# A message-passing layer on one Trainium2 core: one scalar sum and one direction part for a whole group of 1024 edges, with their sums by destination last

## The chip, the cores and the metric

The kernel runs on one core of one Trainium2 chip. The metric is device time in microseconds (us) of one execution of the whole program; lower is better.

## The reference, cut to what matters

The program computes two graph layers on 12,500 nodes with 32 features and 200,000 edges whose destinations are sorted. The change lies in the first one (layer 0), a message from every edge to its destination node:

```python
h = jnp.maximum(_layernorm(x, axis=-1), 0.0)
R = jax.nn.relu(abs_distances[:, None] @ w1 + b1) @ w2 + b2     # 384 numbers per edge
Y = spherical_harmonics(rel_vec)                                 # of the edge's direction
Fj = features[src]                                               # 32 features of the source node
...
acc = acc + _NORM[i] * jnp.einsum('euv,ef,evi,ofi->euo', Rb[..., k], Yf, Fb, C)
...
out = out.at[dst].add(msg)
```

`R` gives each edge six 8 x 8 blocks. An output has 8 scalars and 8 vectors. One of the terms of the vectors is a scalar per channel (8 scalars `coef`, each a sum of 16 products) times the edge's direction: this is the direction part. Layer 1 (three graph convolutions) is not touched.

## The kernel before

Layer 0 goes over 196 groups of 1024 edges, four to a turn of a loop. A group is 8 tiles of 128 edges, one edge to a partition; tiles 0 to 3 are its first half (`h` = 0), tiles 4 to 7 its second. Each engine has its own program, written out by hand in order, and the engines wait for each other on semaphores. For a group `u`:

- **POOL** fetches the source rows: 8 indirect DMAs (`gathers`, L787), one for each tile. Before each it may wait for the indices, for a free buffer of rows (four buffers, freed by ACT's last copy of the group four before, `rows_copied`), and before the first and the fifth for the landing of the four that went out two lots before.
- **ACT** waits for the group's rows, copies them into the layouts that DVE wants (L885 to L892, the last of which sets `rows_copied`), makes the one-hot matrix of destinations (L855, L862), and the hidden layer of the edge weights (L878).
- **PE** computes `R` into PSUM (`radial_pair`, L1927 and L1930, four of them per group, each for two tiles; PSUM holds one half at a time, so a pair waits until DVE has read the pair two before it), sums the messages by destination with the one-hot matrix (`sum_half`, L1945, fp32, each matmul runs as two), and turns the sums (`turn_nodes`, L1959).
- **DVE** multiplies `R` with the features (`products`, L1355 for the scalar parts of four tiles, L1364 twice for the vector parts), sums the scalar summands (`scalar_sums`, L1373), makes the direction part (`direction_part`, L1380), makes the next group's features (`feature_parts` L1331, which waits for `rows_copied`; `feature_along` L1336; `feature_cross` L1343), reduces the sums of the group before (`window_sums`, L1389), and adds them to the accumulator (`window_add`, L1401, twice).

A message lies in `msg` as 264 columns of products in two parts of 8 summands each (parts 0 and 1 of `window_part`) and a tail of 33 columns (part 2), which holds the direction part. `sum_half` used all three parts of a half and waited for that half's direction part (`msg_ready`). `products` of a half waits for `half_summed`, the end of the sums that still read this half of `msg` for the group before.

Of the kernel before, what the change touches and what calls it, by code (L numbers as in the profile page):

```python
# [27 lines left out]
P = 128  # L28
# [3 lines left out]
MUL = 8  # L32
# [4 lines left out]
TPG = 8  # L37
# [7 lines left out]
SW = 64  # L45
# [11 lines left out]
SEG0 = 16 * MUL  # L57
TAIL0 = SEG0 + 16 * OUTS
MSGW = TAIL0 + OUTS
SUMW = 8 * OUTS  # L60
# [69 lines left out]
ALU = mybir.AluOpType  # L130
ACT = mybir.ActivationFunctionType
X = mybir.AxisListType.X


def gnn_kernel(nc, x, src, dst, edge_attr, edge_weight, w1, b1, w2, b2,
               W1, B1, W2, B2, W3, B3, out):
    ctx = ExitStack()
    with ctx:
# [20 lines left out]
        direction = arena[:, 0:NG * TPG * 5].rearrange("p (t c) -> p t c", c=5)  # L159
# [3 lines left out]
        scratch = sb("scratch", [P, 2 * NB * F])  # L163

        msg = scratch[:, 0:2 * 4 * MSGW].rearrange("p (h t c) -> p h t c", h=2, t=4)
        coef = scratch[:, 2 * 4 * MSGW:2 * 4 * MSGW + 2 * 4 * MUL].rearrange("p (h t u) -> p h t u", h=2, t=4)

        lnA = scratch[:, 0:NB * F].rearrange("p (b f) -> p b f", f=F)

# [291 lines left out]
        def when(sems, step, event, each=1, before=0):  # L461


            n = len(sems)
            return sems[event % n], step.times(step.groups * each // n, before * (UNROLL * each // n) + event // n + 1)
# [655 lines left out]
        def _(dve):  # L1121
            v = nc.vector
# [244 lines left out]
                        featV[:, s, 4 * h + t:4 * h + t + 2, :, :].rearrange("p t i s -> p (t i) s").unsqueeze(2)  # L1367
                        .to_broadcast([P, 6, MUL, 16]), ALU.mult).then_inc(prods_done[2 * h + q], 1)

            def scalar_sums(step, u, h):  # L1370

                dve.wait_ge(*when(scalar_prods, step, 2 * u + h, each=2))
                v.tensor_reduce(coef[:, h, :, :], msg[:, h, :, 0:SEG0].rearrange("p t (u s) -> p t u s", s=16),  # L1373
                                X, ALU.add).then_inc(scalars_ready[h], 1)

            def direction_part(step, u, h):

                dve.wait_ge(*when(scalars_ready, step, 2 * u + h, each=2))
                term = msg[:, h, :, TAIL0 + MUL + 1:MSGW].rearrange("p t (i u) -> p t i u", i=3)
                v.tensor_tensor(term, coef[:, h, :, :].unsqueeze(2).to_broadcast([P, 4, 3, MUL]),  # L1380
                                direction[:, bass.ds(step.tile(u) + 4 * h, 4), 0:3].unsqueeze(3)
                                .to_broadcast([P, 4, 3, MUL]),
                                ALU.mult).then_inc(msg_ready[h], 1)

            def window_sums(step, u):

# [5 lines left out]
            def window_add(step, u, w, start, first):  # L1392

                if w == 0:
                    dve.wait_ge(*when(nodes_turned, step, u))
                    if not (first and u == 0):
                        dve.wait_ge(*when(added, step, u - 1))
                else:
                    dve.wait_ge(*when(first_added, step, u))
                window = bass.ds(start, SW)  # L1400
                v.tensor_tensor(accT[0:F + 1, window], accT[0:F + 1, window], psT[0:F + 1, w * SW:(w + 1) * SW],  # L1401
                                ALU.add).then_inc((added if w else first_added)[u % (UNROLL if w else 2)], 1)
# [9 lines left out]
            def layer0(step, first, last):  # L1412
                for u in range(UNROLL):
                    before = not (first and u == 0)
                    after = not (last and u == UNROLL - 1)
                    products(step, u, 0, first)
                    if u == 0:
                        late_start = load_registers(late_starts, step, 0, N - 1, 2)
                        n_far = load_registers(further_0, step, 0, NB)
                    scalar_sums(step, u, 0)  # L1420
                    if before:
                        window_sums(step, u - 1)
                    direction_part(step, u, 0)
                    if after:
                        feature_parts(step, u + 1)
                    products(step, u, 1, first)
                    scalar_sums(step, u, 1)
                    if before:
                        if first and u == 1:
                            dve.wait_ge(acc_cleared, 1)  # L1430
                        window_add(step, u - 1, 0, late_start[2 * u], first)
                    if after:
                        feature_along(step, u + 1)
                    direction_part(step, u, 1)
                    if before:
                        window_add(step, u - 1, 1, late_start[2 * u + 1], first)
                    far_windows(0, step, u, n_far[u])
                    if after:
                        feature_cross(step, u + 1)
# [434 lines left out]
        def _(pe):  # L1874
# [10 lines left out]
            def window_part(there, h, t, part):  # L1885

                slots = there.rearrange("p (o s) -> p o s", s=8)
                terms = msg[:, h, t, SEG0:TAIL0].rearrange("p (o s) -> p o s", s=16)
                if part == 2:
                    return slots[:, :, 0], msg[:, h, t, TAIL0:MSGW]  # L1890
                return slots, terms[:, :, 8 * part:8 * part + 8]
# [40 lines left out]
                last.then_inc(radial_ready[q], 1)  # L1932

            def sum_half(step, u, h, first):
                pe.wait_ge(*when(msg_ready, step, 2 * u + h, each=2))
                if h == 0:
                    pe.wait_ge(*when(onehot_ready, step, u))
                    if not (first and u < 2):
                        pe.wait_ge(*when(nodes_ready, step, u - 2))
                for q in range(2):  # L1940
                    for part in range(3):
                        for w in range(2):
                            t = 2 * q + w
                            there, taken_from = window_part(sums[w * SW:(w + 1) * SW, u % 2, 0:SUMW], h, t, part)
                            last = nc.tensor.matmul(there, onehot[:, u % 2, 4 * h + t, 0:SW], taken_from,  # L1945
                                                    start=(h + q + part == 0), stop=(h == 1 and q == 1 and part == 2),
                                                    tile_position=(0, w * SW))
                last.then_inc(half_summed[h], 1)

            def turn_nodes(step, u, first):  # L1950

# [9 lines left out]
            def layer0(step, first, last):  # L1961
                for u in range(UNROLL):
                    radial_pair(step, u, 2)
                    if u == 0:
                        n_far = load_further(further_0, step, 0)
                    radial_pair(step, u, 3)
                    sum_half(step, u, 0, first)
                    if not (first and u == 0):
                        turn_nodes(step, u - 1, first)
                    if not (last and u == UNROLL - 1):  # L1970
                        radial_pair(step, u + 1, 0)
                        radial_pair(step, u + 1, 1)
                    sum_half(step, u, 1, first)
                    far_windows(0, n_far[u])

            pe.wait_ge(made, 9)
# [309 lines left out]
```

## Time and profile before

| | |
|---|---|
| time, median of 3 runs | 4982.21 us (4981.18 to 4983.14) |
| the profiled execution's own time | 4991.02 us |
| its span, first to last instruction | 4989.0 us |
| granted TensorE clock, mean over the span | 0.863 |
| layer 0: first and last gather issued at | 33.86 us and 2050.02 us |
| busy in 1000 to 1500 us: PE, DVE, ACT, POOL | 422.68, 448.20, 269.39, 373.91 us |

The profiled execution took 8.81 us more than the median of the timed runs; durations below come from it. Busy time of an engine counts its instructions, not the time in which it prepares the next one: for POOL, which issues DMAs by software, the pause between two gathers stands as idle time that "issue" ended.

### The profile page before, as it was taken

What the parts mean: (1) busy time and instruction counts of PE and PEld (TensorE: products, weight loads), DVE (VectorE), ACT (ScalarE), POOL (GpSimd) and SP (SyncE); (2) the same over time, 40 slices, a digit from 0 to 9 for tenths busy, and PEclk for the clock granted to TensorE, in tenths of its full rate; (3) what the DMA queues carried; (4) which work ended last, traced back from release to release, by engine and by line L of the source; (5) the groups of instructions that cost most, each with busy time, mean ns of one, the idle gap of its engine ahead of it and who ended that gap; (6) DMA issues with size and microseconds to landing.
All of it is one profiled execution on the core that took longest, in us unless ns stands there. A gap on an engine that the chain in (4) does not pass through costs nothing.

```text
span 4989.0 us, 171458 instructions
## 1 busy us (share of the span) xinstructions
PE 4016.5 (81%) x62463; PEld 3038.9 (61%) x62464; DVE 3548.9 (71%) x8077; ACT 2699.6 (54%) x6550; POOL 3528.8 (71%) x3660
## 2 busy tenths in 40 slices
PE   4888888888888888656666666999999999777676
PEld 2555555555555555445555555888888888455554
DVE  8988988888889988867777777344444444666566
ACT  4555555555555555477777775554555544544343
POOL 6777777777777777377777775677777774577775
PEclk9999999999999999755555556999999999777776
DMA  3111111111111111433333333333333332455444
GB/s 97 39 39 40 39 38 40 39 38 39 38 41 39 39 39 41 47 81 90 90 92 89 90 89 105 110 105 99 107 107 105 106 105 80 141 145 144 141 142 114
DMA packets 494910, 400.38 MB, mean 80 GB/s; under 512 B 269575, under 2 KB 454828, under 8 KB 493537
## 3 DMA queue, kind: packets, MB, share of 16 engines
q10 hardware_dynamic: 146996, 207.67, 12.3%
q0 software_dynamic: 115712, 109.02, 11.7%
q1 hardware_dynamic: 231536, 74.48, 6.9%
q8 instruction: 459, 7.52, 0.6%
q14 instruction: 207, 1.70, 0.1%
HBM read 375.52 MB, written 15.29 MB: 78 GB/s over the span
## 4 chain that ended last, share of the span: by engine, by line
POOL 36%; DMA 26%; issue 25%; PE 9%; DVE 2%; POOLq 1%; ACT 1%; DVEq 0%; SPq 0%; ACTq 0%
POOL rows L787 36%; DMA rows<-table,idx 25%; PE radial L2070 3%; PE sums L2156 1%; PE psX L2085 1%; PE psT L2085 1%; DMA scratch<-places_d 1%; PE radial L2212 1%; DMA table<-arena 0%; POOLq L765 0%; PE psT L2088 0%; PE radial L2225 0%; POOLq L782 0%; PE radial L2011 0%; DMA xn<-in_x 0%
## 5 line engine op out<-in xcount | busy, mean ns | idle before, releaser
L787 POOL DMA_INDIRECT rows<-table,idx x3616 | 3502.3, 969 | 1337.7 <-issue 1142.3
L2070 PE MATMUL radial<-arena,shared 128*32 128x96 bf16 (+1 forms) x31200 | 910.4, 263 | 184.2 <-DVE shared L1616 67.7
L1945 PEld LDWEIGHTS sums<-scratch,onehot 128*64 128x64 f32 x9408 | 794.3, 137 | 398.2 <-DVE scratch L1380 217.5
L1945 PE MATMUL sums<-scratch,onehot 128*64 128x264 f32 (+1 forms) x9408 | 930.9, 342 | 59.2 <-DVE scratch L1380 22.3
L2070 PEld LDWEIGHTS radial<-arena,shared 128*32 128x32 bf16 (+1 forms) x31200 | 653.1, 114 | 320.5 <-issue 81.7
L1012 ACT CAST scratch<-radial 128x480 bf16<-128x480 f32 x860 | 476.5, 554 | 482.9 <-PE radial L2070 472.3
L1364 DVE TENSOR_TENSOR scratch<-radial,shared 128x768 f32<-128x768 f32 x784 | 709.3, 946 | 0.0
L1930 PE MATMUL radial<-shared 64*128 64x384 f32 x3136 | 653.1, 493 | 0.0
L855 ACT ACTIVATE dist<-iota,rel 128x64 f32<-128x64 f32 (+1 forms) x2368 | 619.2, 343 | 41.0 <-issue 27.1
L885 ACT COPY shared<-rows 128x192 f32<-128x192 f32 x196 | 88.9, 453 | 875.8 <-DMA rows<-table,idx 870.2
L1616 DVE TENSOR_SCALAR shared<-scratch,line 128x640 bf16<-128x640 bf16 (+1 forms) x906 | 418.8, 462 | 181.1 <-PE radial L2070 98.1
L2156 PE MATMUL sums<-onehot,rows 128*128 128x80 f32 (+1 forms) x2844 | 328.5, 276 | 224.0 <-DMA rows<-table,idx 204.0
L1355 DVE TENSOR_TENSOR scratch<-radial,shared 128x1024 f32<-128x1024 f32 x392 | 476.6, 1216 | 30.8 <-issue 16.5
L1927 PE MATMUL radial<-shared 64*128 64x384 bf16 x1568 | 268.8, 333 | 272.2 <-DVE scratch L1364 225.5
L1769 DVE TENSOR_TENSOR accT<-accT,sums 96x80 f32 (+1 forms) x256 | 60.3, 235 | 568.5 <-PE sums L2156 564.0
L2156 PEld LDWEIGHTS sums<-onehot,rows 128*128 128x128 f32 (+1 forms) x2844 | 294.3, 187 | 272.0 <-issue 269.4
L1008 ACT COPY scratch<-radial 128x384 f32<-128x384 f32 x350 | 167.7, 479 | 412.7 <-PE radial L2070 403.0
L1927 PEld LDWEIGHTS radial<-shared 64*128 64x128 bf16 x1568 | 81.3, 93 | 496.3 <-issue 232.2
L1642 DVE TENSOR_TENSOR shared<-iota,shared 128x480 f32<-128x480 f32 x350 | 230.2, 658 | 190.1 <-PE psT L2085 108.2
L1645 DVE TENSOR_TENSOR shared<-radial,shared 128x480 bf16<-128x480 bf16 x860 | 342.4, 400 | 25.9 <-issue 16.0
L1930 PEld LDWEIGHTS radial<-shared 64*128 64x128 f32 x3136 | 291.5, 193 | 6.6 <-issue 6.4
L990 ACT ACTIVATE shared<-scratch,line 128x640 bf16<-128x640 bf16 x304 | 252.1, 829 | 59.5 <-DMA scratch<-places_d 47.8
(236 smaller groups left out, 5462.2 us busy)
## 6 DMA issues: line engine op xcount, KB each, us to landing
scratch<-places_d ACTq DMA_DIRECT2D x242, 800.0 KB
rows<-table,idx POOLq DMA_INDIRECT x3616
shared<-in_edge_weight SPq DMA_DIRECT2D x390, 128.0 KB
idx<-in_src SPq DMA_DIRECT2D x451, 4.0 KB
table<-arena SPq DMA_DIRECT2D x24, 256.0 KB, 2.8
table<-arena SPq DMA_DIRECT2D x2, 1176.0 KB, 10.6
accT<-in_edge_attr SPq DMA_DIRECT2D x2, 1152.0 KB
table<-arena SPq DMA_DIRECT2D x24, 96.0 KB, 2.0
```

The costliest lines, as they stand in the source:

```text
L787: (pool.indirect_dma_start(rows_3[:, r, j, :] if n in (1, 3) else rows[:, r, j, 0:WIDTH[n]], None, tables[n], bass.IndirectOffsetOnAxis(ap ...
L855: ins = nc.scalar.activation(dist[:, j, 0:span], iota[:, 0:span], ACT.Abs, scale=-1.0, bias=rel[:, bass.ds(step.tile(u) + j, 1)])
L1012: nc.scalar.copy(taken[n][:, h, :, :], radial[0][:, h, 0:KC * F3].rearrange("p (t f) -> p t f", f=F3)).then_inc(bucket_copied, 1)
L1355: v.tensor_tensor(msg[:, h, :, 0:2 * SEG0].rearrange("p t (m s) -> p t m s", s=16), radial_all[:, :, 0:256].rearrange("p t (m s) -> p t m ...
L1364: v.tensor_tensor(msg[:, h, t:t + 2, SEG0 + 16 * (MUL + 1):TAIL0].rearrange("p t (n s) -> p t n s", s=16), radial[q][:, :, 256:384].unsque ...
L1616: v.tensor_scalar(from_src[n][:, k % 2, :, :, :], places[v_ % 2][:, :, c * KC * CAP:(c + 1) * KC * CAP].rearrange("p i (t r) -> p i t r", ...
L1645: v.tensor_tensor(by_twos(to_dst[n][:, k % 2, :, :]), row_pairs(iota1_ps, KC), in_pairs(dst_pair[:, v_ % 2, c * KC:(c + 1) * KC, :], BWIN) ...
L1927: nc.tensor.matmul(radial[q % 2][:, k, 0:RDIM], ones_h[half, :], bias_rows[half, :], start=True, stop=False, tile_position=(k * HID0, 0))
L1930: last = nc.tensor.matmul(radial[q % 2][:, k, 0:RDIM], hid[half, u % 2, q, :], w2n[half, 0, :], start=False, stop=True, tile_position=(k * ...
L1945: last = nc.tensor.matmul(there, onehot[:, u % 2, 4 * h + t, 0:SW], taken_from, start=(h + q + part == 0), stop=(h == 1 and q == 1 and par ...
L2070: last = nc.tensor.matmul(d, from_src[n][:, h, i, t, :], table_of(n, s), start=True, stop=True, tile_position=(0, 32 * i))
L2156: mm = nc.tensor.matmul(sums[0:w, u % 2, 0:CWIN], far_rows[j], (onehot if n == 2 else onehot_3)[0:counts[j], u % 2, j, 0:CWIN], start=(j = ...
```

## The change

The two scalar sums of a group (one per half, 128 x 512 to 128 x 32) become one of 128 x 1024 to 128 x 64 after the second half's products, and the two direction parts become one of 128 x 192. On PE, `sum_half` no longer waits for the direction part but for the half's products; it sums parts 0 and 1 alone (8 matmuls instead of 12), and a new function, `sum_tails`, sums the 8 tiles' tails (8 matmuls of 33 columns) at the group's end, after the direction part. `half_summed[1]` is set there now.

```diff
-            def scalar_sums(step, u, h):
-                dve.wait_ge(*when(scalar_prods, step, 2 * u + h, each=2))
-                v.tensor_reduce(coef[:, h, :, :], msg[:, h, :, 0:SEG0].rearrange("p t (u s) -> p t u s", s=16),
-                                X, ALU.add).then_inc(scalars_ready[h], 1)
...
+            def scalar_sums(step, u):
+                for h in range(2):
+                    dve.wait_ge(*when(scalar_prods, step, 2 * u + h, each=2))
+                v.tensor_reduce(coef, msg_tiles[:, :, 0:SEG0].rearrange("p t (u s) -> p t u s", s=16),
+                                X, ALU.add).then_inc(scalars_ready[u % 2], 1)
+            def direction_part(step, u):
+                dve.wait_ge(*when(scalars_ready, step, u))
+                term = msg_tiles[:, :, TAIL0 + MUL + 1:MSGW].rearrange("p t (i u) -> p t i u", i=3)
+                v.tensor_tensor(term, coef.unsqueeze(2).to_broadcast([P, TPG, 3, MUL]),
...
                     products(step, u, 0, first)
...
-                    scalar_sums(step, u, 0)
                     if before:
                         window_sums(step, u - 1)
-                    direction_part(step, u, 0)
                     if after:
                         feature_parts(step, u + 1)
                     products(step, u, 1, first)
-                    scalar_sums(step, u, 1)
+                    scalar_sums(step, u)
                     if before:
...
                         window_add(step, u - 1, 0, late_start[2 * u], first)
+                    direction_part(step, u)
                     if after:
                         feature_along(step, u + 1)
-                    direction_part(step, u, 1)
                     if before:
                         window_add(step, u - 1, 1, late_start[2 * u + 1], first)
...
             def sum_half(step, u, h, first):
-                pe.wait_ge(*when(msg_ready, step, 2 * u + h, each=2))
+                for q in range(2):
+                    pe.wait_ge(*when(prods_done, step, 4 * u + 2 * h + q, each=4))
+                pe.wait_ge(*when(scalar_prods, step, 2 * u + h, each=2))
...
-                    for part in range(3):
+                    for part in range(2):
...
+            def sum_tails(step, u):
+                pe.wait_ge(*when(msg_ready, step, u))
+                for t in range(0, TPG, 2):
+                    for w in range(2):
+                        there, taken_from = window_part(sums[w * SW:(w + 1) * SW, u % 2, 0:SUMW], t // 4, t % 4 + w, 2)
+                        last = nc.tensor.matmul(there, onehot[:, u % 2, t + w, 0:SW], taken_from, start=False,
+                                                stop=(t == TPG - 2), tile_position=(0, w * SW))
+                last.then_inc(half_summed[1], 1)
...
                     sum_half(step, u, 1, first)
+                    sum_tails(step, u)
```

The next two listings are DVE's rows of one group in the middle of a turn, from the vector products of its first half to its last direction part: before, then with the change (line numbers of the changed kernel are 1 or 2 higher; an ISA row sets a register).

```order
L1364 TENSOR_TENSOR scratch<-radial,shared 128x2x384 x2
L1373 TENSOR_REDUCE scratch<-scratch 128x32
L1389 TENSOR_REDUCE nodes<-sums 128x33
L1380 TENSOR_TENSOR scratch<-scratch,arena 128x4x24
L1331 TENSOR_TENSOR shared<-arena,rows 128x576
L1355 TENSOR_TENSOR scratch<-radial,shared 128x4x256
L1364 TENSOR_TENSOR scratch<-radial,shared 128x2x384 x2
L1373 TENSOR_REDUCE scratch<-scratch 128x32
L1401 ISA
L1401 TENSOR_TENSOR accT<-accT,psT 33x64
L1336 TENSOR_REDUCE shared<-shared 128x8x8
L1380 TENSOR_TENSOR scratch<-scratch,arena 128x4x24
```

```order
L1365 TENSOR_TENSOR scratch<-radial,shared 128x2x384 x2
L1391 TENSOR_REDUCE nodes<-sums 128x33
L1332 TENSOR_TENSOR shared<-arena,rows 128x576
L1356 TENSOR_TENSOR scratch<-radial,shared 128x4x256
L1365 TENSOR_TENSOR scratch<-radial,shared 128x2x384 x2
L1375 TENSOR_REDUCE scratch<-scratch 128x64
L1403 ISA
L1403 TENSOR_TENSOR accT<-accT,psT 33x64
L1382 TENSOR_TENSOR scratch<-scratch,arena 128x8x24
L1337 TENSOR_REDUCE shared<-shared 128x8x8
```

Between the two halves' products only the reduction of the group before (L1389, now L1391) and the next group's features (L1331, now L1332) are left; the scalar sum and the direction part, twice the size, stand behind the second half's products, and the direction part has moved ahead of `feature_along`.

The next two are PE's rows of the group's second half, with the semaphores that each waits for: the last two radial pairs (for the next group), then the sums; before, then with the change.

```order
L1927 MATMUL radial<-shared 128x384 [waits prods_done2,hid_ready0]
L1927 MATMUL radial<-shared 128x384
L1930 MATMUL radial<-shared 128x384 x2
L1927 MATMUL radial<-shared 128x384 [waits prods_done3]
L1927 MATMUL radial<-shared 128x384
L1930 MATMUL radial<-shared 128x384 x2
L1945 MATMUL sums<-scratch,onehot 64x264 [waits msg_ready1]
L1945 MATMUL sums<-scratch,onehot 64x264 x3
L1945 MATMUL sums<-scratch,onehot 64x33 x2
L1945 MATMUL sums<-scratch,onehot 64x264 x4
L1945 MATMUL sums<-scratch,onehot 64x33 x2
```

```order
L1927 MATMUL radial<-shared 128x384 [waits prods_done2,hid_ready0]
L1927 MATMUL radial<-shared 128x384
L1930 MATMUL radial<-shared 128x384 x2
L1927 MATMUL radial<-shared 128x384 [waits prods_done3]
L1927 MATMUL radial<-shared 128x384
L1930 MATMUL radial<-shared 128x384 x2
L1947 MATMUL sums<-scratch,onehot 64x264 [waits scalar_prods1,prods_done3,prods_done2]
L1947 MATMUL sums<-scratch,onehot 64x264 x7
L1958 MATMUL sums<-scratch,onehot 64x33 [waits msg_ready1]
L1958 MATMUL sums<-scratch,onehot 64x33 x7
```

The wide sums now follow the radial pairs without a wait of their own for the direction part, which only the eight narrow sums of the whole group wait for. ACT, POOL and SP have the same rows in both programs.

## Rows read from the trace of the kernel before

**Rows 1.** The page, busy time of each engine, and two engines' 40 slices.
```profile
PE 4016.5 (81%) x62463; PEld 3038.9 (61%) x62464; DVE 3548.9 (71%) x8077; ACT 2699.6 (54%) x6550; POOL 3528.8 (71%) x3660
...
DVE  8988988888889988867777777344444444666566
...
POOL 6777777777777777377777775677777774577775
```

**Rows 2.** Busy time by stage, 1000 to 1500 us: PE, PEld, DVE, ACT, POOL, clock, DMA.
```profile
1000.00:1500.00 500.00, 422.68 (x3563) 280.23 (x3561) 448.20 (x784) 269.39 (x784) 373.91 (x392) 0.99 0.19 39
```

**Rows 3.** The chain of waits within 400 to 1900 us, by line.
```profile
by line: DMA rows<-table,idx 44.3%; POOL rows L787 30.8%; issue 23.4%; POOLq L782 0.7%; POOLq L765 0.6%; POOLq L549 0.2%; POOLq L781 0.1%
```

**Rows 4.** POOL's timeline: start, us, instruction, idle before and what ended it.
```profile
33.86 1.11 POOL L787 DMA_INDIRECT rows<-table,idx  x1 [27.96 <-DMA idx<-in_src]
...
198.08 1.54 POOL L787 DMA_INDIRECT rows<-table,idx  x1 [1.95 <-issue]
...
1001.03 0.95 POOL L787 DMA_INDIRECT rows<-table,idx  x1 [0.30 <-issue]
1002.28 0.95 POOL L787 DMA_INDIRECT rows<-table,idx  x1 [0.30 <-DMA rows<-table,idx]
...
2050.02 0.95 POOL L787 DMA_INDIRECT rows<-table,idx  x1 [0.30 <-issue]
```

**Rows 5.** Who waited for whom, 400 to 1900 us: total us, times, longest.
```profile
ACT shared L885 <- DMA rows<-table,idx: 689.1, 148, 6.8
POOL rows L787 <- issue: 289.8, 896, 2.1
...
DVE shared L1331 <- ACT shared L892: 127.0, 137, 3.2
POOL rows L787 <- DMA rows<-table,idx: 86.3, 283, 0.3
...
DVE scratch L1355 <- PE radial L1930: 9.2, 11, 1.3
```

**Rows 6.** Instruction groups of DVE, 400 to 1900 us: count, busy us, mean ns, idle before.
```profile
L1355 DVE TENSOR_TENSOR scratch<-radial,shared 128x1024 f32<-128x1024 f32 x294 | 357.5, 1216 | 22.1 <-issue 12.8 <-PE radial L1930 9.2
L1373 DVE TENSOR_REDUCE scratch<-scratch 128x32 f32<-128x512 f32 x295 | 198.7, 673 | 0.0
L1331 DVE TENSOR_TENSOR shared<-arena,rows 128x576 f32<-128x576 f32 x147 | 111.5, 758 | 127.4 <-ACT shared L892 127.0
L1380 DVE TENSOR_TENSOR scratch<-scratch,arena 128x96 f32<-128x96 f32 x295 | 71.5, 242 | 0.0
L1389 DVE TENSOR_REDUCE nodes<-sums 128x33 f32<-128x264 f32 x148 | 61.9, 418 | 0.0
...
L1343 DVE TENSOR_TENSOR shared<-shared 128x192 f32<-128x192 f32 x147 | 50.7, 345 | 0.0
```

**Rows 7.** Timeline of DVE and PE around one group's halves (columns as in 4).
```profile
1007.50 0.68 DVE L1373 TENSOR_REDUCE scratch<-scratch 128x32 f32<-128x512 f32 x1
...
1007.83 0.82 PE L1930 MATMUL radial<-shared 64*128 64x384 f32 x4
...
1008.80 2.35 PE L1945 MATMUL sums<-scratch,onehot 128*64 128x264 f32 x24
...
1010.69 1.81 DVE L1364 TENSOR_TENSOR scratch<-radial,shared 128x768 f32<-128x768 f32 x2
...
1012.73 0.81 PE L1930 MATMUL radial<-shared 64*128 64x384 f32 x4
```

**Rows 8.** Layer 0's end: the last group's sums, and what follows them.
```profile
2055.41 0.24 ACT L892 COPY shared<-rows 128x64 f32<-128x64 f32 x1
...
2055.96 0.74 DVE L1331 TENSOR_TENSOR shared<-arena,rows 128x576 f32<-128x576 f32 x1
...
2069.07 2.35 PE L1945 MATMUL sums<-scratch,onehot 128*64 128x264 f32 x24 [1.34 <-DVE scratch L1380]
...
2073.14 0.21 DVE L1401 TENSOR_TENSOR accT<-accT,psT 33x64 f32 x1 [0.55 <-DVE accT L1401]
```

More of the change, by code:

```diff
@@ L165, in gnn_kernel @@
         msg = scratch[:, 0:2 * 4 * MSGW].rearrange("p (h t c) -> p h t c", h=2, t=4)
-        coef = scratch[:, 2 * 4 * MSGW:2 * 4 * MSGW + 2 * 4 * MUL].rearrange("p (h t u) -> p h t u", h=2, t=4)
+        msg_tiles = scratch[:, 0:2 * 4 * MSGW].rearrange("p (t c) -> p t c", t=TPG)
+        coef = scratch[:, 2 * 4 * MSGW:2 * 4 * MSGW + TPG * MUL].rearrange("p (t u) -> p t u", t=TPG)
         lnA = scratch[:, 0:NB * F].rearrange("p (b f) -> p b f", f=F)
@@ L1368, in products @@
                         .to_broadcast([P, 6, MUL, 16]), ALU.mult).then_inc(prods_done[2 * h + q], 1)
-            def scalar_sums(step, u, h):
-                dve.wait_ge(*when(scalar_prods, step, 2 * u + h, each=2))
-                v.tensor_reduce(coef[:, h, :, :], msg[:, h, :, 0:SEG0].rearrange("p t (u s) -> p t u s", s=16),
-                                X, ALU.add).then_inc(scalars_ready[h], 1)
[L1376 to L1383, printed above, removed]
+            def scalar_sums(step, u):
[7 more added lines that the diff above has]
+                v.tensor_tensor(term, coef.unsqueeze(2).to_broadcast([P, TPG, 3, MUL]),
+                                direction[:, bass.ds(step.tile(u), TPG), 0:3].unsqueeze(3)
+                                .to_broadcast([P, TPG, 3, MUL]),
+                                ALU.mult).then_inc(msg_ready[u % 2], 1)
             def window_sums(step, u):
@@ L1945, in sum_half @@
                             last = nc.tensor.matmul(there, onehot[:, u % 2, 4 * h + t, 0:SW], taken_from,
-                                                    start=(h + q + part == 0), stop=(h == 1 and q == 1 and part == 2),
-                                                    tile_position=(0, w * SW))
-                last.then_inc(half_summed[h], 1)
+                                                    start=(h + q + part == 0), stop=False, tile_position=(0, w * SW))
+                if h == 0:
+                    last.then_inc(half_summed[0], 1)
+            def sum_tails(step, u):
[6 more added lines that the diff above has]
+                last.then_inc(half_summed[1], 1)
             def turn_nodes(step, u, first):
```

## The prediction, made before the changed kernel was run

> **What bounds the kernel now.** I read the page first. Over the whole span PE is busiest, and in the slices of layer 0 (the first sixteen or so) DVE stands at 8 and 9 tenths while POOL stands at 7 [rows 1]. The stage table makes that exact: in 500 us of layer 0 DVE is busy 448.20 us, 90%, and POOL 373.91 us, 75% [rows 2]. The reader should see how easily this misleads: DVE looks like the limit, and the change takes work off DVE.
>
> The second view is the chain of waits inside layer 0. It holds no DVE, PE or ACT line at all: the gathers' landing, the gathers on POOL and "issue" make up 98.5% of it [rows 3]. POOL's timeline says why. A gather is busy 0.95 us, 0.30 us pass, and the next starts: one per 1.25 us. The 0.30 us is the same whether its end is put down to "issue" or to an earlier gather's landing [rows 4], and over 1500 us no gather's idle time is put down to an engine: 289.8 us to issue, 86.3 us to landings of at most 0.3 us each [rows 5]. So POOL sends gathers out as fast as it can prepare them. Now and then a longer pause of about 2 us comes, of which one row is shown, also put down to issue [rows 4]. From the first gather to the last, 1567 steps take 2016.16 us, 1.287 us each with pauses and the start [rows 4]. In the steady part it is 392 gathers, 49 groups, in 500 us [rows 2]: 10.20 us a group.
>
> The third view is who waits for whom. Of the 10.20 us, DVE works 448.20/49 = 9.15 us and is idle 1.06 us. Most of that is one place: `feature_parts` (L1331) waits for ACT's last copy in 137 of 147 groups, 127.0 us, 0.86 us a group; and ACT, before its first copy, waits 689.1 us in 148 groups for gathered rows, 4.7 us each [rows 5]. The row group says the same from DVE's side: nothing else there has idle time, but for 22.1 us ahead of L1355 [rows 6]. The pace runs from POOL through ACT to DVE, and DVE keeps up with about a tenth to spare.
>
> The Trainium skill, page Perfetto Trace Analysis, section Identifying the Most-Contended Engine, says that the engine with the highest occupancy is the contended one and is to be optimized first. By that rule DVE is the bound here and what the change saves on DVE shortens every group; this trace does not agree, since its 90% engine waits for a 75% one. The same page's section on what "DMA-bound" means counts an issuing engine whose sequencer is full of DMA preparation as a bound of its own, and that is what the rows of POOL look like.
>
> **The change, part by part.**
>
> *Two scalar sums into one.* Removed: 2 x 673 ns. Added: one reduction of 1024 elements, which this trace does not hold. Its upper bound is the two together, 1.35 us (nothing saved). The lower comes from the slope between the reductions of 264 and 512 elements, (673 - 418)/248 = 1.03 ns an element: 673 + 512 x 1.03 = 1.20 us. The product of 1024 elements takes 1.22 us [rows 6]. I take 1.21, so 0.14 us saved.
>
> *Two direction parts into one.* Removed: 2 x 242 ns. Added: 128 x 192, as L1343 has it, 345 ns [rows 6]; at most the old 484. Saved: 0.14 us. Together DVE saves 0.27 us a group, between 0 and 0.28. Where DVE waits for ACT every group this turns into 0.27 us more waiting at the same place: worth nothing.
>
> *Less cover for the third and fourth radial pair.* Between the two halves' products DVE used to do a scalar sum, the window reduction, a direction part and `feature_parts`; now it does 0.42 + 0.76 = 1.18 us of work there [rows 6]. The pair that the second half's products wait for ends 1.04 us after the first half's products end (1013.54 against 1012.50) [rows 7]. So it is covered even with no wait in between, and `feature_parts` still waits for ACT in most groups, longer than before, since DVE comes to it earlier. Cost: 0; if the instructions overlap so that the cover shrinks by a tenth, 0 to 0.1 us, taken out of that same waiting. Without that cover it would be 1.04 us a group.
>
> *Sums moved behind the direction part.* PE's matmuls are the same in number. Counted from the start of the scalar sum (1007.50), the next group's radial pairs end at +1.15 us [rows 7]. Then 16 of the wide instructions, at 2.35/24 = 0.098 us each, run to +2.75; before, PE sat there until the direction part. DVE's scalar sum, a window add and the direction part end by about +1.8. The 16 narrow instructions start at +2.75 and end by +4.3, taking them to be as dear as the average of the old mix; they are a third of it in both orders. Who waits: `window_sums` and the next group's second products on DVE, and the next radial pair on PE. DVE reaches `window_sums` only after feature work and the next group's first products, the latter alone 1.22 + 1.81 us [rows 6, 7]: +1.8, some 0.7 for adds and features, 3.0, so about +5.5. Slack is 1.2 us. PE's next pair waits for the first vector product, about 0.9 us earlier, +4.6: slack 0.3 us, and what lateness would pass it is again caught by the wait for ACT. Cost: 0.
>
> *The one-hot matrix on ACT* waits for these sums two groups back, a group's time of slack. *POOL* waits for none of the changed steps: its buffers are freed by ACT's copies, which wait for DVE's products of two groups back.
>
> *The ends.* They aren't paced by the gathers, so here changes count once. At the end, from the last copy (2055.65) to the last window add (2073.35), DVE runs through [rows 8]. It saves there a half's scalar sum and direction part that now fall into the merged ones of the same two groups; I count the moves one by one: it may start `feature_parts` 0.26 us earlier (2055.96 to 2055.70 with a semaphore's 0.05); a half's sum and direction part of the last group leave the middle (-0.9); two merged sums and direction parts take the place of two single ones (+0.54 + 0.10, twice); and the last group's second products, with no features in between, wait for the radial pair, 1.04 less 0.42 [rows 6, 7], +0.6. Sum: +0.7 us. After the direction part PE has 16 instructions left where it had 24 in 2.35 us [rows 8]: -0.8 us. Net: about 0, with 1 us either way. At the start, POOL is held by the landing of other loads; half a microsecond may move there.
>
> **The sum.** 196 groups x 0 + 0 (+/- 1.5) us on the profiled execution's 4991.02 us. That execution stands 8.81 us above the median of the timed runs, so on the median: 4982.21 + 0 = 4982 us. About 0.2%, 10 us, is what a measurement of this kernel can tell from no change.
>
> **The rivals.**
>
> *DVE is the bound after all* (the rule of occupancy, or a loop by which POOL follows DVE that the waits don't name). Then each group gets shorter by up to 0.27 us: 196 x 0.27 = 53 us, 4929 us; half of it, where instructions already overlap, 4956. For it: 90% against 75% busy. Against it: 0.86 us of waiting for ACT per group, ACT's 4.7 us of waiting for rows, and an unbroken 1.25 us between gathers [rows 4, 5]. Chance 0.06.
>
> *A new wait outgrows the slack*, on the other side. The place is DVE's second products: they now need the radial pair with less cover, and the narrow sums of the group before. DVE's slack is 1.06 us idle plus 0.27 us saved, 1.33 us a group. Below that nothing shows; above it every 0.1 us costs 196 x 0.1 = 20 us, so 5002 us for a tenth too much, and 5233 us if the pair (1.04) and the narrow sums (16 x 0.098 = 1.57) both lay bare: (2.61 - 1.33) x 196 = 251 us. For it: PE has only 0.3 us of slack at its next pair, and DVE's waits for PE do exist, 9.2 us in 11 cases [rows 5]. Against it: each of the two steps has its own cover. Chance 0.04.
>
> *No change* is the forecast, 0.90.
>
> **How the numbers follow.** The range has to hold the ends' 1.5 us and the scatter of executions, of which the profiled one shows 8.8 us above the median: 4982 +/- 9, 4973 to 4991. It leaves out both rivals, 1 in 10. Faster by over 0.2%: 0.06; within: 0.90; slower: 0.04.
>
> **What would show it.** Right: 392 gathers in 500 us again, with 0.30 us between them; DVE's busy time per group down by about 0.2 to 0.3 us and its wait ahead of `feature_parts` up by as much; one reduction of about 1.21 us; little idle time ahead of the second products; narrow sums that end before DVE reads them. Wrong: gathers at another pace; idle time ahead of the products put down to PE that exceeds 1.3 us a group; or no wait for ACT ahead of `feature_parts`. The forecast fails if POOL's pace hangs on DVE in a way that no semaphore shows.

## The result, and the profile after

The changed kernel took 5001.71 us (median of 7 runs, 4992.65 to 5005.23) against 4983.14 us before (7 runs): ratio 1.0034, interval 1.0024 to 1.0043, 18.6 us slower. The forecast of no change was wrong, and 5001.71 lies 11 us above its range. The profiled execution of the changed kernel took 4998.16 us, span 4996.2 us.

Layer 0, the only part that the change rewrites, went as forecast. First POOL's timeline (start, us, instruction, idle before and what ended it), to be held against [rows 4]:

```profile
34.26 1.11 POOL L788 DMA_INDIRECT rows<-table,idx  x1 [28.36 <-DMA idx<-in_src]
...
1002.22 0.94 POOL L788 DMA_INDIRECT rows<-table,idx  x1 [0.30 <-issue]
...
2046.21 0.94 POOL L788 DMA_INDIRECT rows<-table,idx  x1 [0.30 <-issue]
```

The gathers go out with the same 0.30 us between them; from the first to the last it is 2011.95 us, 4.2 us less than before. Most of that is no gain of the change: in the traces of the experiments below that leave layer 0 as it was before it is 2012.7 to 2015.4 us, and in those with the change and no more work in layer 0 it is 2011.0 to 2011.4, so that the change itself can have brought 1 to 4 us, too little to tell in the times. The stage table of 1000 to 1500 us (PE, PEld, DVE, ACT, POOL, clock, DMA), against [rows 2]:

```profile
1000.00:1500.00 500.00, 418.56 (x3576) 261.67 (x3576) 447.66 (x688) 269.54 (x784) 373.82 (x393) 0.99 0.19 39
```

393 gathers instead of 392. DVE has 96 instructions fewer and is busy 0.54 us less in 49 groups, 0.01 us a group instead of the 0.27 us forecast. The waits of 400 to 1900 us, against [rows 5]:

```profile
ACT shared L886 <- DMA rows<-table,idx: 683.6, 148, 6.9
...
DVE shared L1332 <- ACT shared L893: 133.3, 146, 3.3
...
DVE scratch L1356 <- PE radial L1930: 0.9, 2, 0.5
```

DVE still waits for ACT in almost every group, 133.3/148 = 0.90 us a group against 0.86, and hardly ever for PE. So layer 0 holds no loss, and the 18.6 us lie elsewhere. First gathers cut the trace into stages: from layer 0's first gather to the first convolution's first, 2088.6 us before and 2086.2 after; from the first convolution's first gather to its last, 958.6 and 956.3; from the second's first to the third's first, 1158.5 and 1173.8; the third's, 662.1 and 658.4. All that is longer is the **second convolution, whose code the change doesn't touch**: +15.3 us in these two executions. In all they differ by 7.1 us only (4998.16 against 4991.02), since the one before stands 7.9 us above its median and was slower in the other stages.

There PE goes through a loop and comes back to its start five times, about every 126 us. PE's waits within 3130 to 4230 us (total us, times, longest), before:

```profile
PE radial L2070 <- DVE shared L1616: 6.3, 3, 2.3
PE radial L2070 <- issue: 4.6, 2, 2.4
```

and after:

```profile
PE radial L2083 <- issue: 17.7, 5, 3.7
```

These are the same five places. Before, PE stood there 10.9 us in all and three times of five DVE was the last it waited for; after, it stands 17.7 us, five times, for nothing that the profile shows. PE's timeline at the first of them, before:

```profile
3398.71 1.33 PE L2085 MATMUL psX<-scratch,shared 128*96 128x128 f32 x10
3402.36 1.30 PE L2070 MATMUL radial<-arena,shared 128*32 128x128 f32 x40 [2.31 <-DVE shared L1616]
3404.01 2.01 PE L2156 MATMUL sums<-onehot,rows 128*128 128x80 f32 x16 [0.36 <-DMA rows<-table,idx]
3405.86 1.27 PE L2085 MATMUL psX<-scratch,shared 128*96 128x128 f32 x10
```

and after:

```profile
3392.22 1.33 PE L2098 MATMUL psX<-scratch,shared 128*96 128x128 f32 x10
3397.16 1.30 PE L2083 MATMUL radial<-arena,shared 128*32 128x128 f32 x40 [3.60 <-issue]
3398.82 3.70 PE L2169 MATMUL sums<-onehot,rows 128*128 128x80 f32 x16 [0.36 <-DMA rows<-table,idx]
3402.31 2.37 PE L2098 MATMUL psX<-scratch,shared 128*96 128x128 f32 x10
```

The pause is 1.29 us longer, and then the same 16 matmuls take 3.70 us instead of 2.01. The stage table has the reason in its clock column (last but two), after:

```profile
3380.00:3392.00 12.00, 12.00 (x232) 10.63 (x225) 5.30 (x11) 6.74 (x19) 9.26 (x10) 1.00 0.23 62
3397.20:3404.00 6.80, 6.44 (x64) 6.17 (x65) 0.70 (x2) 1.75 (x6) 5.06 (x6) 0.61 0.27 67
```

and before, the same stretch behind the pause:

```profile
3402.40:3409.20 6.80, 6.44 (x114) 5.84 (x115) 1.92 (x4) 3.70 (x14) 5.28 (x6) 1.00 0.37 101
```

After the 3.60 us of idleness PE has a mean granted clock of 0.61, most of the 6.8 us at the lower of its two levels (1.2 GHz), and gets 64 matmuls done where it did 114; it had been busy for all of the 12 us from 3380 on. The first turn is the clearest case; at three of the other four the lower clock comes before the change, too, but for a shorter time. The 10 us from the second turn's radial matmuls on, before and after:

```profile
3527.88:3537.88 10.00, 10.00 (x160) 8.85 (x161) 3.06 (x7) 4.58 (x15) 7.56 (x9) 0.83 0.29 82
```

```profile
3527.21:3537.21 10.00, 9.65 (x116) 8.88 (x117) 1.91 (x4) 3.97 (x14) 7.56 (x9) 0.66 0.25 63
```

By turns the clock there is 1.00, 0.83, 1.00, 0.83 and 0.83 before, and 0.66 at all five after. From first to fifth turn a pass of PE takes (3916.22 - 3397.16)/4 = 129.8 us instead of (3906.58 - 3402.36)/4 = 126.1: 3.7 us a turn, 18.5 us for five.

What differs for PE there? The program is the same but for its place: `sum_half` waits on three semaphores where it waited on one, two more instructions in each of the twelve groups that are written out, and in the built program PE has 24 more instructions of 64 bytes ahead of the later loops. The page's list of DMA queues shows code being loaded, here before:

```profile
q8 instruction: 459, 7.52, 0.6%
```

and after:

```profile
q8 instruction: 464, 7.60, 0.6%
```

That is 7.52 MB/459 = 16,384 bytes a packet, the room of 256 such instructions, and five packets more for five turns. The trace has the packets' times, too. Queue q8 in the last microseconds ahead of the first turn's radial matmuls, before (3398 to 3402.36 us):

```profile
q8 instruction: 1, 0.02, 1.9%
```

and after (3392 to 3397.16 us):

```profile
q8 instruction: 2, 0.03, 3.6%
```

So it is at each of the five turns: one packet before, two after. Before, the one takes 1.0 to 1.5 us and ends 1.6 to 1.8 us ahead of PE's matmuls; after, the second starts while the first is under way, takes 1.8 to 2.4 us and ends 1.7 to 2.1 us ahead of them. The longer pause goes with a second packet of code at the turn.

### The profile page after: what moved, and what is told of

It reads as the page before. It is cut to its first block, busy times and chain, and to the rows that moved or that the text cites. A ratio compares the mean times of both kernels' runs of the same rounds, so it can differ in the third digit from the quotient of the medians.

```text
span 4996.2 us, 171466 instructions
## 1 busy us (share of the span) xinstructions
PE 4005.2 (80%) x62463; PEld 2971.8 (59%) x62464; DVE 3540.7 (71%) x7685; ACT 2699.3 (54%) x6550; POOL 3522.1 (70%) x3660
## 3 DMA queue, kind: packets, MB, share of 16 engines
q0 software_dynamic: 115712, 109.02, 11.7%
## 4 chain that ended last, share of the span: by engine, by line
POOL 37%; DMA 26%; issue 25%; PE 8%; DVE 2%; POOLq 1%; ACT 1%; DVEq 0%; SPq 0%; ACTq 0%
POOL rows L788 37%; DMA rows<-table,idx 25%; PE radial L2083 3%; PE sums L2169 1%; PE psX L2098 1%; PE psT L2098 1%; PE radial L2225 1%; DMA table<-arena 0%; POOLq L766 0%; POOLq L783 0%; PE radial L2238 0%; PE radial L2024 0%; DMA xn<-in_x 0%; DVE rows L1830 0%; POOLq L778 0%
## 5 line engine op out<-in xcount | busy, mean ns | idle before, releaser
L2083 PE MATMUL radial<-arena,shared 128*32 128x96 bf16 (+1 forms) x31200 | 913.0, 264 | 190.8 <-ACT shared L1000 66.5
L1947 PE MATMUL sums<-scratch,onehot 128*64 128x264 f32 x6272 | 849.1, 405 | 3.4 <-issue 2.5
L2083 PEld LDWEIGHTS radial<-arena,shared 128*32 128x32 bf16 (+1 forms) x31200 | 653.8, 114 | 328.9 <-issue 91.2
L1947 PEld LDWEIGHTS sums<-scratch,onehot 128*64 128x64 f32 x6272 | 554.2, 136 | 317.4 <-issue 225.2
```

Source lines behind the costliest of these rows:

```text
L2083: last = nc.tensor.matmul(d, from_src[n][:, h, i, t, :], table_of(n, s), start=True, stop=True, tile_position=(0, 32 * i))
```

## The experiments

**Theory A**: the place of PE's code costs the time, by the turns of the second convolution's loop. **B**: layer 0 ends at another moment, and what follows meets other work at other times. **C**: layer 0 itself is slower in runs without a profile. What these kernels add is idle work, or waits that are long satisfied.

| run | PE instructions ahead of the loop, against before | q8 packets, in all and at a turn | PE's five turns: idle us, one pass us | turns of five with the clock at 0.66 or less | ratio to before (interval) |
|---|---|---|---|---|---|
| before | 0 | 459, 1 | 10.9, 126.1 | 0 | |
| after | +24 | 464, 2 | 17.7, 129.8 | 5 | 1.0034 (1.0024 to 1.0043) |
| e1_before_pe24 | +24 | 464, 2 | 17.5, 129.5 | 4 | 1.0029 (1.0020 to 1.0039) |
| e2_after_pe32 | +56 | 466, 2 | 16.1, 129.7 | 4 | 1.0019 (1.0010 to 1.0028) |
| e3_after_pe232 | +256 | 460, 1 | 10.6, 126.7 | 1 | 1.0000 (0.9991 to 1.0009) |
| e4_after_late | +24 | 465, 2 | 16.9, 129.8 | 5 | 1.0039 (1.0026 to 1.0053) |
| e5_after_few_waits | 0 | 459, 1 | 10.6, 127.1 | 2 | 1.0000 (0.9990 to 1.0009) |
| e6_after_pe128 | +152 | 470, 1 at each of two pauses | 23.9, 132.0 | 5 | 1.0053 (1.0037 to 1.0069) |
| e9_before_pe24_behind | 0 (24 behind it) | 459, 1 | 10.8, 126.2 | 1 | 1.0000 (0.9991 to 1.0009) |
| e10_before_dve128 | 0 (DVE +128) | 459, 1 | 10.9, 127.0 | 1 | 1.0022 (1.0013 to 1.0031) |

Idle time is that of PE ahead of the loop's first radial matmuls (`L2070` before, `L2083` after), read as above; a pass is worked out from the first and the fifth turn, as above. Packets at a turn are those that start in PE's pause or within 2 us ahead of it; the clock is that of the 10 us from the turn's (last) radial matmuls behind a pause on.

**e1_before_pe24**: the kernel before, and 48 waits long satisfied (24 instructions) at PE's start.

```diff
+            for _ in range(48):
+                pe.wait_ge(made, 9)
             pe.wait_ge(made, 9)
             pe.wait_ge(meta_ready, 3)
```

> The kernel before, with 24 more PE instructions (48 waits, already satisfied, two to an instruction) at the start of PE's program, where PE waits anyway; nothing else differs. What is to be explained: after the change PE pauses 3.4 to 3.7 us at each turn of the loop of the second convolution, whose code is the same, against 2.0 to 2.4 us before. Theory A (place of the code: the change makes PE's program 24 instructions longer ahead of that loop): the pause grows to 3.4 us or more here too, with layer 0 untouched, and the time to about 4983 + 18 to 22 = 5001 to 5005 us. Theory B (time: layer 0 ends some 4 us earlier, and the turns of the later loops meet the clock's steps and the transfers otherwise): pause 2.0 to 2.4 us, 4983 us. Theory C (layer 0 itself is slower in runs without a profile): 4983 us.

Measured 4996.24 us. Without any of the change, 24 instructions that do nothing bring most of the loss (13.6 us of 18.6, less than expected; the intervals overlap), and pauses like those after the change:

```profile
PE radial L2072 <- issue: 17.5, 5, 3.7
```

**e2_after_pe32** and **e3_after_pe232**: the kernel after, with 64 and 464 such waits (32 and 232 instructions) at the same place.

> The changed kernel with 32 more PE instructions (64 satisfied waits) at the start of PE's program. Theory A: the loop of the second convolution lies elsewhere again, 56 instructions from where it was before the change; the pause falls back to 2.0 to 2.4 us and the time to 4983 less the 3.8 us that layer 0 gained, 4977 to 4984 us. Theories B and C: pause 3.4 us or more (B) and 5002 us (B and C).

> The changed kernel with 232 more PE instructions, so that every later loop of PE lies 256 instructions (16384 bytes, the size of the packets in which the profile's PE instruction queue loads) from where it lay before the change. Theory A with that load size as the period: pause 2.0 to 2.4 us, 4977 to 4984 us. Theory A without such a period: anything. Theories B and C: 5002 us.

e2: 4992.42 us, with long pauses; that a shift of 56 would be a good place was a miss. Its loss, 9.8 us, is about half of the changed kernel's at pauses nearly as long; no run shows why. e3: 4985.17 us, the loss is gone. With 24 + 232 = 256 instructions, one packet of code, the loop lies relative to the packets where it lay before, and the pauses end on DVE again:

```profile
PE radial L2085 <- DVE shared L1616: 8.1, 4, 2.2
PE radial L2085 <- issue: 2.5, 1, 2.5
```

**e4_after_late**: the kernel after, with five DVE operations of about 1.2 us at layer 0's end, so that what follows starts 4 to 5 us later at the same place of code.

```diff
+            for _ in range(5):
+                link(v.tensor_tensor(onehotX[:, :, :], same_line, same_line, ALU.is_equal))
```

> The changed kernel with five vector operations of about 1.2 us each (on an unused buffer) on DVE at the end of layer 0, where DVE waited 1.7 us: all that follows comes about 4.4 us later, about when it came before the change; PE's program is the same as in the changed kernel. Theory A: pause still 3.4 us or more, 5002 + 4 = 5006 us. Theory B: the later stages fall back into step as before, pause 2.0 to 2.4 us, about 4984 us. Theory C: 5006 us.

Measured 5004.59 us, pauses of 3.15 to 3.73 us: another moment takes nothing away (in this trace the second convolution starts 4.5 us later than after the change). B falls, and C with e3, whose layer 0 is that of after.

**e5_after_few_waits**: the kernel after, with one wait in `sum_half` instead of three (the last vector product of a half comes behind the others on DVE), so that PE's program is as long as before and nothing is padded.

```diff
-                for q in range(2):
-                    pe.wait_ge(*when(prods_done, step, 4 * u + 2 * h + q, each=4))
-                pe.wait_ge(*when(scalar_prods, step, 2 * u + h, each=2))
+                pe.wait_ge(*when(prods_done, step, 4 * u + 2 * h + 1, each=4))
```

> The changed kernel with sum_half waiting for the second vector product of its half alone: DVE finishes the other two products of the half before it, so the two waits left out order nothing more. PE's program has then just as many instructions as before the change, with nothing padded. Theory A (place of PE's code): pause at the turns of the second convolution 2.0 to 2.4 us, from its first gather to the third convolution's first 1152 to 1159 us, time 4980 to 4986 us, no change from before. A rival, that the order of the sums itself (wide ones early, narrow ones last) costs the time: 5000 us as with the change.

Measured 4983.11 us against 4981.59. This is the change alone: worth nothing, as forecast. DVE's program, whose length the change alters as well, is that of the changed kernel here, so that costs nothing either. Its five turns:

```profile
PE radial L2081 <- DVE shared L1616: 10.6, 5, 2.5
```

**e6_after_pe128**: the kernel after, with 128 more PE instructions at the start.

> The changed kernel with 128 more PE instructions at the start of PE's program: the loop of the second convolution then lies 152 instructions from its place before the change (0 and 256: short pause; 24 and 56: long pause). Theory A: the pause is one of the two again, with the time that belongs to it, 4980 to 4986 us at 2.0 to 2.4 us, 4992 to 5004 us at 3 us or more; which one tells where in the 256 the bad places lie. If the pause is short and the time is not, or the other way round, the link from pause to time falls.

Measured 5010.04 us, the slowest place tried and more than the 4992 to 5004 us expected of a long pause. PE now pauses twice at every turn, ahead of the loop's first matmuls and once more a little later; the second of them at the second turn, on PE's timeline:

```profile
3516.27 0.86 PE L2085 MATMUL radial<-arena,shared 128*32 128x128 f32 x24 [2.52 <-issue]
3519.47 1.08 PE L2085 MATMUL radial<-arena,shared 128*32 128x128 f32 x16 [2.34 <-issue]
```

**e9_before_pe24_behind**: the 24 instructions of e1 in the kernel before, but behind the third convolution, ahead of `pe.wait_ge(conv_done, 3)` and PE's last transposes.

> The kernel before, with the same 24 PE instructions as in the run with 24 at PE's start (48 satisfied waits), but placed behind the third convolution's loops, ahead of PE's last transposes. Theory A (what costs is that code ahead of the second convolution's loop moves the loop): nothing moves ahead of the loop, so its turns keep PE pauses of 2.0 to 2.5 us, the second convolution keeps 1153 to 1161 us, and the median is that of the kernel before, 4982 within 6 us. A rival, by which a longer PE program costs wherever the instructions stand: 4996, as with the 24 at the start.

Measured 4989.63 us against 4988.38 on that chip. So it is the place and not the length of the program.

**e10_before_dve128**: the kernel before, with 256 satisfied waits (128 instructions) at DVE's start.

> The kernel before, with 128 more DVE instructions (satisfied waits) at DVE's start, where DVE waits for its first loads. If only PE's place counts, since only PE's loop is long enough to be paced by it: 4982 within 6 us, DVE's pauses at the five turns of the second convolution 2.3 to 2.9 us as before. If DVE's place counts in the same way as PE's: DVE's pauses of 2.3 to 2.7 us become 3.4 or more, PE waits for them, and the median rises by 10 to 25 us; or they become shorter, and the median falls by up to 5 x 2 = 10 us.

Measured 4998.98 us against 4988.38, but not by the turns, which are as before. DVE's first reduction:

```profile
18.96 2.29 DVE L1174 TENSOR_REDUCE meta_i<-accT 98x4 int32<-98x2048 int32 x1 [17.88 <-issue]
```

It starts at 18.96 us where before's starts at 7.23, and the first gather at 45.02 instead of 33.86, 11.2 us later, which is about the loss of 10.6. I had taken DVE's wait for its loads as cover for the added waits; it was too short. On DVE's place the run says nothing: its code comes in smaller packets on another queue. The added 128 x 64 = 8,192 bytes brought no packet more on q8 and one of just that size more on q14 (208 in all, against 207), at 18.2 us, and q14's next three come as before, 11.1 us later. So DVE's loops were moved by one whole packet.

The last three runs ask what the change would do if DVE were the bound. Two idle DVE operations a group (1024 and 512 elements, 1.20 and 0.67 us) make it so. **e7_before_dve_slow** and **e8_after_dve_slow** have the long one behind the second half's products, the short one ahead of `feature_cross`:

```diff
                     products(step, u, 1, first)
+                    v.tensor_tensor(onehotX[:, 0:8, :], iota[:, :].unsqueeze(1).to_broadcast([P, 8, WIN]),
+                                    iota[:, :].unsqueeze(1).to_broadcast([P, 8, WIN]), ALU.is_equal)
...
+                    v.tensor_tensor(onehotX[:, 0:4, :], iota[:, :].unsqueeze(1).to_broadcast([P, 4, WIN]),
+                                    iota[:, :].unsqueeze(1).to_broadcast([P, 4, WIN]), ALU.is_equal)
```

> The kernel before with two idle vector operations per group of layer 0 on an unused buffer, 1.22 + 0.68 = 1.9 us. With 9.15 + 1.9 = 11.05 us of work DVE must become the bound of layer 0, whose gathers would take 10.02 us a group: from the first gather to the last (2016 us before) about 196 x 1.0 = 200 us more, 2200 us, and DVE's wait ahead of feature_parts goes. If POOL's pace were slowed by something else, it stays near 2016 us. (The looks at layer 0 alone count here; the added code moves later loops of DVE.)

> The changed kernel with the same two idle vector operations. With DVE the bound, what the change saves on DVE must show: first to last gather 196 x 0.27 = 53 us shorter than in the kernel before with the same operations, at least half of it; if the merged operations save nothing, no difference; if the new order adds waits for PE on DVE, longer.

e7: 5123.26 us; from the first to the last gather it is 2141.9 us, 125.7 more than before and not the 200 expected, which were worked out with 10.02 us a group before (2016.16/196 is 10.29) and with durations, which overlap. e8: 5224.97 us, 102 us slower, where I had thought a gain likelier. DVE's scalar products in 400 to 1900 us (count, busy us, mean ns, idle before), e7:

```profile
L1355 DVE TENSOR_TENSOR scratch<-radial,shared 128x1024 f32<-128x1024 f32 x278 | 334.9, 1205 | 0.0
```

and e8, with the direction part's row:

```profile
L1356 DVE TENSOR_TENSOR scratch<-radial,shared 128x1024 f32<-128x1024 f32 x267 | 324.7, 1216 | 54.1 <-PE radial L1934 54.1
...
L1382 DVE TENSOR_TENSOR scratch<-scratch,arena 128x192 f32<-128x192 f32 x133 | 47.6, 358 | 5.3
```

In e7 DVE never stops. In e8 it waits 54.1/133 = 0.41 us a group for the radial pair of the second half, and 0.04 us ahead of the direction part. Together 0.45 us, and 196 x 0.45 = 88 us: from the first gather to the first convolution's first gather it is 2220.2 us in e7 and 2307.9 in e8, 87.7 more. The rest comes at the second convolution, 1155.7 and 1174.4 us, with other stages a little shorter.

**e11_after_dve_slow_cover**: e8 with the long operation moved between the first half's products and the feature work, where it covers that pair.

> The kernel after, with the same two idle DVE operations per group as in the run of after with slow DVE (1024 and 512 elements), but the long one moved: between the first half's products and the feature work, not behind the second half's products. It covers the radial pair that the second half's products wait for. If the 0.41 us a group that DVE waited there for PE was lack of cover: that wait falls under 0.1 us a group and the total comes to that of the slowed kernel before, 5123, or up to 10 us more for the second convolution's turns and 8 us more for the direction part's wait on the scalar sum: 5123 to 5145. If the sums at the group's end themselves hold DVE up (PE late by them): the wait stays near 0.4 us or turns up elsewhere, and the total stays at 5200 or above.

```profile
L1356 DVE TENSOR_TENSOR scratch<-radial,shared 128x1024 f32<-128x1024 f32 x278 | 336.0, 1209 | 0.0
...
L1382 DVE TENSOR_TENSOR scratch<-scratch,arena 128x192 f32<-128x192 f32 x139 | 50.0, 360 | 4.4
```

Measured 5142.17 us. The wait is gone, and the same stretch takes 2221.1 us, 0.9 more than e7's; the rest of the 18.9 us is the second convolution's, 1176.8 us against 1155.7, with other stages a little shorter. So e8's loss in layer 0 was lack of cover, and even where DVE sets the pace with cover given, the merged instructions save nothing.

## Why the prediction was wrong, point by point

**"The sum" failed**, as "196 groups x 0 + 0 (+/- 1.5) us". Its "0" per group held. What was missing is a term for everything behind layer 0: "The ends" counted the last group of layer 0 and stopped, on the silent ground that code that isn't changed takes its time as before. The second convolution took 15.3 us more in the two profiles; by the medians the whole program took 18.6 more. e1 (place alone, no change: loss), e5 (change alone, no shift: none), e3 (shift of a whole packet: none) and e9 (same instructions behind the loop: none) show the cause: 24 instructions ahead of the loop on PE. None of the rivals held it.

The Trainium skill, page Runtime: NRT & Kernel Launch, section Instruction fetch mechanics, says that an engine's instructions are refilled in blocks of 16 KiB, 256 instructions, that crossing into the next block is mostly hidden, and that a taken branch whose target isn't loaded stalls the engine until it is. PE's packets of 16,384 bytes, one or two of them under way in each pause at the loop's turns, and e3's return after 256 instructions agree. It gives no price; here it is 10.9 us of idleness for five turns at a good place and up to 23.9 at a bad one, with the slower clock behind it.

*What bounds the kernel now*: right for layer 0. 0.30 us between gathers again, POOL's 373.82 us, and e5's ratio of 1.0000; *DVE is the bound after all* is refuted.

*Two scalar sums into one*, *Two direction parts into one*: the merged instructions last 1.21 and 0.36 us by their rows, as forecast, but the saving of 0.27 us was mis-sized, 0.01 measured. I added durations, and those overlap. DVE's timeline in e7 (old order) and then in the kernel after:

```profile
1202.32 0.67 DVE L1373 TENSOR_REDUCE scratch<-scratch 128x32 f32<-128x512 f32 x1
1202.91 0.20 DVE L1401 TENSOR_TENSOR accT<-accT,psT 33x64 f32 x1
1203.04 0.35 DVE L1336 TENSOR_REDUCE shared<-shared 128x64 f32<-128x192 f32 x1
1203.32 0.24 DVE L1380 TENSOR_TENSOR scratch<-scratch,arena 128x96 f32<-128x96 f32 x1
1203.48 0.20 DVE L1401 TENSOR_TENSOR accT<-accT,psT 33x64 f32 x1
```

```profile
1006.15 1.21 DVE L1375 TENSOR_REDUCE scratch<-scratch 128x64 f32<-128x1024 f32 x1
1007.27 0.20 DVE L1403 TENSOR_TENSOR accT<-accT,psT 33x64 f32 x1
1007.52 0.36 DVE L1382 TENSOR_TENSOR scratch<-scratch,arena 128x192 f32<-128x192 f32 x1
1007.80 0.37 DVE L1337 TENSOR_REDUCE shared<-shared 128x64 f32<-128x192 f32 x1
```

From start to start the old sum holds DVE 0.59 us and the old direction part 0.16, twice each: 1.50. The new ones hold it 1.12 and 0.28, and the window add between them 0.25 instead of 0.13, since the direction part behind it, which needs the sum, starts only 0.16 us after the sum's end: 1.52 with that 0.12. Over 400 to 1900 us the medians are the same to 0.01 us. Nothing is saved. The Trainium skill, page Vector Engine (DVE) Microarchitecture Reference, section Measured stream behaviour on trn2, gives 1.04 ns a column and about 75 ns for each instruction in a queue without gaps; an estimate from these figures is 0.61 us for 512 columns and 1.14 for 1024. These rows come close, 0.59 and 1.12; the wait between sum and direction part isn't in such a figure.

*Less cover*, and the rival *A new wait outgrows the slack*: the mechanism and its place were right, and it stayed hidden, with 0.9 us of waiting for PE in 148 groups. e8 shows it uncovered at 0.41 us a group, and e11 that cover removes it. That the time to spare, 0.86 us of waiting for ACT, kept it from costing anything is what e5 says.

*Sums moved behind the direction part*: the narrow sums are cheaper than I took them. PE's timeline after:

```profile
1007.24 2.15 PE L1947 MATMUL sums<-scratch,onehot 128*64 128x264 f32 x16
1009.11 0.71 PE L1958 MATMUL sums<-scratch,onehot 128*64 128x33 f32 x16
```

0.71 us instead of 1.57, and 2.15 for the 16 wide ones instead of 1.57. The narrow ones start 2.96 us after the scalar sum's start and end 3.67 after it, where the prediction had +2.75 (2.72 by its own terms) and +4.3. Nothing waited for them. The 0.05 us for a semaphore in "The ends", for which the prediction showed no row, is 0.03 in the trace of before (from the end of L892 to the start of L1331 where DVE waited, 170 cases).

The pause and the clock behind it share the loss. The pauses are 17.7 - 10.9 = 6.8 us of it. For the clock an estimate can be worked out from the 10 us behind each turn, in which PE was busy for 9.6 us or more: at 0.66 it loses 3.4 us, at 0.83 1.7, so five turns lose 17.0 us after and three of them 5.1 before, 11.9 us more. Together 18.7 us, against 18.5 by the passes. But the lower clock doesn't follow the length of the pause strictly: in the rows of the table other than e6 it was at 0.66 or less behind 18 of 20 pauses with two packets and behind 5 of 25 with one.

Open: why two packets come at one place of the loop and one at another. Which of PE's instructions a packet holds no row names, nor why e6 pauses twice.

## What to carry to other kernels

An edit that adds a few instructions to an engine's program moves every later loop of that engine, and that alone was worth up to 0.5% here: compare the stages that the edit doesn't touch, look at the idle time at the loops' turns, and test with padding before the edit is judged. Where the time to spare decides, count instructions from start to start and not by their durations, and find each wait's cover by name: a merge that saves an instruction can take the cover off a wait on another engine.

## What the runs showed of the hardware

A turn of PE's loop costs 1.9 to 2.6 us of idleness at a good place of the code, with one packet of 16,384 bytes under way, and 2.9 to 3.8 us at a bad one, with two (at the worst place PE paused again a little later, with one packet each time); moving the code by 256 instructions, one packet, gives the good place back. After 3.60 us of idleness PE's granted clock was 0.61 over the next 6.8 us, and 16 matmuls took 3.70 us instead of 2.01; by the estimate above that lower clock cost more than the growth of the pauses. DVE's code came in packets of 8,192 bytes. And waits long satisfied aren't free: 128 such instructions held DVE's first reduction back by 11.7 us, 0.09 us each.
